# Rows of a mixture-of-experts layer: turned by DMA transposes in fp16 parts instead of on TensorE

## The chip, the cores and the metric

One Trainium2 chip, one of its cores. The metric is the device time of one launch in microseconds (us), median of three runs: 1318.4 us before the change (1317.33 to 1322.51).

## The reference, cut to what matters

The input `x` has 32 batches of 128 rows by 512 columns. First an attention over a context, then a feed-forward layer with a shared expert and 8 routed experts, of which each row takes 2:

```python
x = x + attention(layernorm(x), ctx, ctx, lengths)            # per batch: 8 heads of 16 rows
def ffn(h):                                                   # h = layernorm(x), 4096 rows of 512
    shared = silu(h @ shared_gate_w) * (h @ shared_up_w) @ shared_down_w
    logits = h @ router_w                                     # 8 experts
    top_val, top_idx = top_k(logits, 2)
    probs = zeros.at[rows, top_idx].set(sigmoid(top_val))
    xin = probs.T[:, :, None] * h[None]                       # each expert, its rows
    gate, up = split(einsum('etd,edf->etf', xin, gate_up_w))  # 512 -> 2 x 256
    return shared + einsum('eti,eid->etd', silu(gate) * up, down_w).sum(0)
x = x + ffn(layernorm(x))
```

## The kernel before, in words

Each engine has one program written out in a fixed order; semaphores tie them together. A tile is 128 rows of 512 columns. The attention (`attention`, up to about 742 us of the span) is one stretch over 32 batches, and leaves its result, tile by tile, in DRAM as `x2_dram`. What follows is `feed_forward`, in two parts.

**Router and shared expert.** A loop of 41 steps (`for s in range(B + LEAD)`, B = 32, LEAD = 9). In step s the row tile s is prepared: SyncE has loaded it (`load_x2`, L1079 on), VectorE takes its statistics 4 steps ahead (`norm_stats`, `norm_moments`), GpSimd makes the scale and shift of two tiles at a time (`scale_rows`), ScalarE normalises it to fp32 (`norm`, L1576), TensorE turns it in four 128x128 transposes (`turn`, L1730), ScalarE copies the turned tile from PSUM once as fp32 for the router (`copy_xt`, L1590) and once as fp16 high part (`high_xt`, L1600), VectorE subtracts to get the fp16 low part (`low`, L1352). TensorE then multiplies with the router in fp32 (`router`, L1747). Matrix products with fp16 parts are done as high x high, high x low and low x high (`WHOLE`), 12 matmuls of 512 columns for gate and up (`gate_up`, L1759) and 6 for down (`down`, L1779); the hidden tile between them is turned on TensorE (`turn_hidden`, L1769). The shared expert works on tile s - 9, so the first 9 steps have only turns and router, and the last 9 only the shared expert. Beside this, VectorE picks the two experts of each row (`top`), groups of four tiles are ranked (`choose`, `rank`, `place`), and GpSimd scatters one 16-byte entry per row into a list in DRAM (`list_tokens`, `list_pads`: 64 and 16 indirect DMAs), then reads the list back (`load_list`); each entry holds the row number, the router value, and scale and shift of the row.

SyncE's own queue in a step of this loop: `load_x2(s + 6)` first, then parts of what is left of the attention (`finish`), a load of the experts' down weights, and `write_out(s - 10)`. `load_x2(t)` waits only that x2 is written and that its place among 17 is free, so SyncE runs ahead of the other engines.

**Experts.** 71 tiles of 128 rows, each of one expert. Per tile GpSimd gathers the rows of fp32 `x2_dram` (`gather`, L1288), ScalarE normalises them (`norm_rows`, L1648), TensorE turns them (L1730), ScalarE and VectorE make the parts again, then gate and up (L1838, 12 matmuls), the hidden tile's turn (L1769) and down (L1857, 6 matmuls); ScalarE scales the result (`copy_y`, L1666), and GpSimd adds it to the output in DRAM by an indirect DMA (`add_y`, L1307). `add_y(i)` waits for the addition i - 2, and at tiles where two experts meet for i - 1 too.

## Time and profile before

| | us |
|---|---|
| median of 3 runs | 1318.4 |
| the profiled execution's own time | 1317.2 |
| its span | 1315.5 |
| TensorE busy | 1185.5 (90%) |
| VectorE, ScalarE, GpSimd busy | 896.1, 916.3, 846.5 |
| attention | 0 to about 742 |
| router and shared expert | 742.7 to 970.6 |
| experts on TensorE | 970.6 to 1297.4 |

TensorE's matmuls are pipelined, so the duration of one (379 ns) is longer than the distance of two starts; the time of a group of matmuls is read as the distance from its start to the next group's. A row of the timeline says in brackets how long the engine was idle before it, and what ended that.

### The profile page before, as it was taken

The numbers are of one execution on the slowest core, as the hardware profiler recorded it, in microseconds if no ns is written. First come the engines' busy times: TensorE is split into PE (matmuls) and PEld (weight loads), VectorE is DVE, ScalarE is ACT, GpSimd is POOL, SyncE is SP. The second block draws the span as 40 slices with busy tenths as digits, with TensorE's granted clock in tenths as the row PEclk, the third lists the DMA queues.
The fourth block names the chain that finished last, engine by engine and source line by source line (L and its number), as shares of the span: only waits on it lengthen the run. The fifth ranks groups of instructions, "written<-read, shape, count | busy, mean of one in ns | idle before, by whom it ended". The sixth has DMA issues, their size and how long they took to land.

```text
span 1315.5 us, 27002 instructions
## 1 busy us (share of the span) xinstructions
PE 1185.5 (90%) x9153; PEld 495.4 (38%) x9153; DVE 896.1 (68%) x1412; ACT 916.3 (70%) x1361; POOL 846.5 (64%) x1109
## 2 busy tenths in 40 slices
PE   2888899899999989999999776989999999999994
PEld 0222222222222322232232354645455555555552
DVE  6887899799989989999999364656643333333331
ACT  1686798799989878888888743657245556555562
POOL 6355576876699898999972366467425555555552
PEclk9998999899999989999999867999999999999997
DMA  4387764455555555565643651331136666666673
GB/s 132 93 246 244 210 182 137 138 167 169 154 161 157 164 151 165 162 181 148 189 137 107 191 200 49 96 82 52 62 97 113 126 114 113 124 111 107 123 124 45
DMA packets 129356, 181.72 MB, mean 138 GB/s; under 512 B 29950, under 2 KB 63742, under 8 KB 129224
## 3 DMA queue, kind: packets, MB, share of 16 engines
q1 hardware_dynamic: 110632, 142.26, 36.8%
q0 software_dynamic: 18592, 37.73, 16.2%
q8 instruction: 79, 1.29, 0.4%
q14 instruction: 53, 0.43, 0.1%
HBM read 109.15 MB, written 70.24 MB: 136 GB/s over the span
## 4 chain that ended last, share of the span: by engine, by line
PE 43%; DMA 20%; issue 10%; POOL 10%; ACT 7%; DVE 5%; SPq 4%; POOLq 1%; ACTq 0%; DVEq 0%
PE o_ps L758 16%; DMA out_dram<-f_x,ids_all 16%; PE score_ps L739 8%; PE score_ps L720 8%; PE f_gu_ps L1759 4%; ACT probs L636 3%; PE f_down_ps L1779 2%; DVE neg_max L567 2%; ACT o_sb L643 2%; POOL f_x_first L1288 2%; DMA stack<-nm_rows 1%; PE f_plan_ps L1747 1%; SPq L262 1%; POOL list_dram L1235 1%; PE turn_ps L697 1%
## 5 line engine op out<-in xcount | busy, mean ns | idle before, releaser
L567 DVE TENSOR_REDUCE neg_max<-score_ps 128x2 f32<-128x1024 f32 x512 | 606.8, 1213 | 67.2 <-PE score_ps L720 62.7
L636 ACT ACTIVATE probs<-score_ps 128x1024 f32<-128x1024 f32 x512 | 521.9, 1023 | 97.9 <-PE score_ps L739 90.9
L758 PE MATMUL o_ps<-probs,v_t 128*32 128x256 f32 x4096 | 334.1, 398 | 18.3 <-ACT o_sb L643 16.6
L720 PE MATMUL score_ps<-stack 48*128 48x512 f16 x1024 | 206.2, 399 | 42.0 <-DMA stack<-split_dram 26.7
L739 PE MATMUL score_ps<-stack 50*128 50x512 f16 x1024 | 203.6, 394 | 6.8 <-DMA stack<-nm_rows 5.1
L1307 POOL DMA_INDIRECT out_dram<-f_x,ids_all x71 | 112.3, 1582 | 142.4 <-DMA out_dram<-f_x,ids_all 63.2
L1838 PE MATMUL f_gu_ps<-gate_up,f_xt 128*128 x852 | 195.5, 379 | 0.0
L758 PEld LDWEIGHTS o_ps<-probs,v_t 128*32 128x32 f32 x4096 | 83.0, 108 | 160.9 <-issue 153.1
L1376 DVE TENSOR_TENSOR f_hid_t<-f_ht_ps,f_hid_t 128x256 f16<-128x256 f32 x103 | 43.7, 424 | 127.0 <-ACT f_hid_t L1617 127.0
L739 PEld LDWEIGHTS score_ps<-stack 50*128 50x128 f16 x1024 | 49.2, 93 | 206.9 <-issue 108.8
L1516 DVE SCALAR_TENSOR_TENSOR f_hid<-f_gu_ps,up_scale_all,f_gate 128x256 f32<-128x256 f32 x71 | 34.4, 484 | 121.4 <-ACT f_gate L1657 121.4
L1838 PEld LDWEIGHTS f_gu_ps<-gate_up,f_xt 128*128 128x128 f16 x852 | 83.4, 98 | 84.5
L1857 PE MATMUL f_down_ps<-f_down,f_hid_t 128*128 x426 | 103.5, 379 | 0.6 <-ACT f_hid_t L1617 0.6
L720 PEld LDWEIGHTS score_ps<-stack 48*128 48x128 f16 x1024 | 51.2, 94 | 137.1 <-ACT probs L636 73.1
L1648 ACT ACTIVATE f_xn<-f_x_first,x_shift_all,x_scale_all 128x512 f32<-128x512 f32 x71 | 57.5, 810 | 49.8 <-DMA f_x_first<-x_dram,ids_all 49.5
L1759 PE MATMUL f_gu_ps<-gate_up,f_xt 128*128 128x512 f16 x384 | 90.9, 388 | 0.0
L1657 ACT ACTIVATE f_gate<-f_gu_ps,gate_scale_all 128x256 f32<-128x256 f32 x71 | 33.6, 473 | 80.1 <-PE f_gu_ps L1838 80.0
L1288 POOL DMA_INDIRECT f_x_first<-x_dram,ids_all x71 | 69.5, 978 | 30.4 <-issue 15.8
L1245 POOL DMA_INDIRECT list_dram<-p_entry,p_slot x64 | 62.9, 983 | 25.2 <-issue 17.9
L427 POOL TENSOR_SCALAR nm_scaled<-neg_max 128x16 f32<-128x16 f32 x64 | 16.6, 259 | 95.3 <-DVE neg_max L567 95.3
L1617 ACT ACTIVATE f_hid_t<-f_ht_ps 128x256 f16<-128x256 f32 x103 | 38.6, 375 | 45.2 <-PE f_ht_ps L1769 44.7
L413 POOL TENSOR_SCALAR q_norm<-x_in,moments,q_scale 128x512 f32<-128x512 f32 x31 | 64.3, 2074 | 0.0
(248 smaller groups left out, 1610.7 us busy)
## 6 DMA issues: line engine op xcount, KB each, us to landing
stack<-split_dram SPq DMA_DIRECT2D x384, 64.0 KB, 2.3
split_dram<-split_sb SPq DMA_DIRECT2D x64, 256.0 KB, 3.5
o_dram<-o_sb SPq DMA_DIRECT2D x128, 128.0 KB, 4.0
x_in<-in_x_dram SPq DMA_DIRECT2D x32, 256.0 KB, 3.7
ctx_sb<-in_ctx_dram SPq DMA_DIRECT2D x32, 256.0 KB, 4.0
gate_up<-in_L_ffn_gate_up_w_dram SPq DMA_DIRECT2D x8, 1024.0 KB, 6.5
num<-o_dram SPq DMA_DIRECT2D x32, 256.0 KB
x_again<-in_x_dram SPq DMA_DIRECT2D x32, 256.0 KB
```

Source lines behind the costliest of these rows:

```text
L413: nc.gpsimd.tensor_scalar(q_norm[:, :], x_in[:, p], moments[:, 0:1], q_scale[:, 1:2], ALU.subtract, ALU.mult).then_inc(q_normed, 1)
L567: nc.vector.tensor_reduce(neg_max[:, t % 2, pair // 2, :, column_of:column_of + 1], score_ps[:, (2 * n) % SCORE_RING], AX.X, ALU.max, nega ...
L636: nc.scalar.activation(probs[:, n % PROBS_RING], score_ps[:, slot], ACT.Exp, scale=1.0 / SCORE_SCALE)\
L720: last = nc.tensor.matmul(score_ps[:, (2 * n) % SCORE_RING, half], stack[rows, t % 2, 0, pair, g * P:(g + 1) * P], stack[rows, t % 2, 1, p ...
L739: last = nc.tensor.matmul(score_ps[:, (2 * (n + STEPS) + 1) % SCORE_RING, half], stack[rows, t % 2, 1, pair, g * P:(g + 1) * P], stack[row ...
L758: last = nc.tensor.matmul(o_ps[row:row + SLOT, cols], v_t[:, t % 2, g, 2 * pair + half, :], probs[:, n % PROBS_RING, half, q * L // 2:(q + ...
L1245: G.indirect_dma_start(out=entries, out_offset=bass.IndirectOffsetOnAxis(ap=slot[:, g, k, r:r + 1], axis=0), in_=entry[:, GROUP * g + r, k ...
L1288: G.indirect_dma_start(out=rows_at(i), out_offset=None, in_=x_rows, in_offset=bass.IndirectOffsetOnAxis(ap=keep["ids"][:, i:i + 1], axis=0))\
L1307: G.indirect_dma_start(out=out_rows, out_offset=bass.IndirectOffsetOnAxis(ap=keep["ids"][:, i:i + 1], axis=0), in_=y_at(i), in_offset=None ...
L1759: last = nc.tensor.matmul(gu_ps[:, j % 2], xt[:, j % XT_RING, x_part, c], chunk_16(w16, E * DC + c, w_part), start=(x_part + w_part + c == ...
L1838: last = nc.tensor.matmul(gu_ps[:, j % 2], xt[:, j % XT_RING, x_part, c], w16[:, bass.ds(start, 2 * F)], start=(x_part + w_part + c == 0), ...
L1857: last = nc.tensor.matmul(down_ps[:, j % 2], hid_t[:, j % 2, h_part, c], down_16[:, bass.ds(start, D)], start=(h_part + w_part + c == 0), ...
```

## The change

Rows are no longer turned on TensorE.

- ScalarE normalises a tile to fp32 (`norm_rows`) and copies it as fp16 high part (`high_rows`), VectorE subtracts to get the low part (`low`), all of it in SBUF and untransposed. Both parts lie side by side, 128 x 1024 fp16 (`rows`, a ring of 3).
- SyncE issues a DMA transpose of that tile into `xt_at(t)` (8 blocks of 128 x 128), and a write of the same tile to a new DRAM tensor `rows_dram` (`turn_rows`). This is done two steps ahead of the router (ROW_AHEAD = 2). In SyncE's queue it stands first in a step, and `load_x2(s + 6)` last.
- The first three tiles are prepared by VectorE while the attention ends (`first_rows`), and turned by SyncE before `write_o` of the last batch (`first_turns`).
- The router multiplies with fp16 parts: 12 matmuls of 8 columns; its weights are scaled and split with the others (chunk 39).
- The experts gather split rows from `rows_dram` (the same 2 KB per row) and SyncE turns each gathered tile (`turn_gathered`); ScalarE's and VectorE's work on gathered rows is gone, and the list's entry is 8 bytes instead of 16.
- The shared expert no longer starts 9 steps late: `TILE_AT` gives 23 of its tiles to the first 32 steps, none in 9 of these, and 9 to the last 9 steps. The lag grows from 1 to 9.
- The order within steps: on TensorE `turn_hidden` and `down` go one tile later; on VectorE `low_hidden` and `accumulate` go to the end of a step, `choose` comes ahead of `low`; statistics 5 steps ahead instead of 4.

```diff
-LEAD = 9
-X_RING = 17
+HOLD = 9
+FFN_STEPS = B + HOLD
+SHARED_BY = tuple((s + 1) * (B - HOLD) // B if s < B else s + 1 - HOLD for s in range(FFN_STEPS))
+TILE_AT = tuple(n - 1 if n > (SHARED_BY[s - 1] if s else 0) else None for s, n in enumerate(SHARED_BY))
+X_RING = 18
 X_FIRST = 6
-AHEAD = 4
+AHEAD = 5
+ROW_AHEAD = 2
+ROW_RING = 3
-XT_RING = 10
+XT_RING = 12
+XT_FIRST = 3
+FINISH_AT = (1, 4, 6, 8)
-ENTRY = 4
+ENTRY = 2
...
+    def turned(eng, j):
+        eng.wait_ge(xt_loaded[j % XT_SEMS], 16 * (j // XT_SEMS + 1))
+    def turn_rows(sp, t):
+        if t < XT_FIRST:
+            sp.wait_ge(first_steps, 3 * (t + 1))
+        else:
+            sp.wait_ge(row_low, t - XT_FIRST + 1)
...
+        if t >= XT_RING:
+            sp.wait_ge(gu_done, t - XT_RING + 1)
+        sp.dma_start_transpose(out=xt_at(t), in_=rows[:, t % ROW_RING]).then_inc(xt_loaded[t % XT_SEMS], 16)
+        sp.dma_start(rows_dram[t], rows[:, t % ROW_RING]).then_inc(rows_written[t % ROW_RING], 16)
...
+        def turn_gathered(i):
+            j = B + i
+            sp.wait_ge(gathered[i % G_RING], 16 * (i // G_RING + 1))
+            sp.wait_ge(gu_done, j - XT_RING + 1)
+            sp.dma_start_transpose(out=xt_at(j), in_=gathered_at(i)).then_inc(xt_loaded[j % XT_SEMS], 16)
         sp.wait_ge(before["pv_done"], STEPS * B)
-        for s in range(B + LEAD + 2):
+        for s in range(FFN_STEPS):
+            j = TILE_AT[s]
+            if live(s + ROW_AHEAD) and s + ROW_AHEAD >= XT_FIRST:
+                turn_rows(sp, s + ROW_AHEAD)
+            if s in FINISH_AT:
+                finish(FINISH_AT.index(s))
+            if s % 2 == 0 and live(s // 2, E):
+                sp.dma_start(down_in[:, s // 2], down_w[s // 2].rearrange("(c p) n -> p c n", p=P))\
+                    .then_inc(down_loaded, 16)
+            if j is not None and live(j - 3):
+                write_out(j - 3)
             if live(s + X_FIRST):
                 load_x2(sp, s + X_FIRST)
-            if s % 2 == 1 and s < 8:
-                finish(s // 2)
-            if live(s - 2, E):
...
-            if live(s - LEAD - 1):
-                write_out(s - LEAD - 1)
+        write_out(B - 3)
+        for i in range(TILES):
+            turn_gathered(i)
+            if i in (1, 2):
+                write_out(B - 3 + i)
...
         def low(t):
-            dve.wait_ge(xt_high, t + 1)
-            V.tensor_tensor(xt[:, t % XT_RING, 1], turn_at(t).rearrange("k (c t) -> k c t", c=DC),
-                            xt[:, t % XT_RING, 0], ALU.subtract).then_inc(xt_low, 1)
+            dve.wait_ge(row_high, t - XT_FIRST + 1)
+            V.tensor_tensor(rows[:, t % ROW_RING, D:], xn[:, t % XN_RING], rows[:, t % ROW_RING, 0:D], ALU.subtract)\
+                .then_inc(row_low, 1)
...
-        for s in range(B + LEAD):
-            j = s - LEAD
-            if live(j - 1):
-                low_hidden(j - 1)
-            if live(j - 2):
-                accumulate(j - 2)
+        for s in range(FFN_STEPS):
+            j = TILE_AT[s]
             if live(s + AHEAD) and s + AHEAD >= X_FIRST:
                 norm_stats(dve, s + AHEAD)
             if live(s - 1):
...
+            if r == 0 and 0 <= g < GROUPS_T:
+                choose(g)
+                add_counts(g)
+            if live(s + ROW_AHEAD) and s + ROW_AHEAD >= XT_FIRST:
+                low(s + ROW_AHEAD)
...
-            if live(j):
+            if j is not None:
                 hidden(j)
+                if live(j - 1):
+                    low_hidden(j - 1)
+                if live(j - 2):
+                    accumulate(j - 2)
...
+            for x_part, w_part in WHOLE:
+                for c in range(DC):
+                    last = nc.tensor.matmul(logits_of(t), xt_at(t)[:, x_part * DC + c],
+                                            keep["router_16"][:, w_part, c * E:(c + 1) * E],
...
             if i < TILES:
                 gate_up_expert(i, this)
+                of_last.append(this)
             if i + 1 < TILES:
-                of_next = owner(i + 1)
-                turn(B + i + 1)
-            if i == 0:
-                down(B - 1)
+                this = owner(i + 1)
+            if i <= TILES:
+                turn_hidden(j - 1)
+            if i < 2:
+                down(j - 2)
             else:
-                down_expert(i - 1, of_last)
-            if i < TILES:
-                turn_hidden(B + i)
+                down_expert(i - 2, of_last.pop(0))
```

## Rows read from the trace of the kernel before

**Rows 1.** Stretches: busy us (instructions) by engine, granted clock, DMA share, GB/s
```profile
742.70:778.60 35.90, 24.34 (x123) 20.93 (x124) 21.49 (x101) 17.13 (x29) 16.20 (x24) 0.57 0.80 265
778.60:928.80 150.20, 130.76 (x754) 78.78 (x753) 83.30 (x330) 85.74 (x177) 100.38 (x135) 0.93 0.25 65
928.80:970.60 41.80, 39.95 (x201) 19.21 (x200) 24.81 (x86) 12.50 (x24) 14.31 (x16) 1.00 0.30 96
970.60:1297.40 326.80, 324.12 (x1708) 175.73 (x1705) 114.62 (x215) 188.92 (x353) 173.94 (x135) 1.00 0.62 111
```

**Rows 2.** TensorE in one expert tile: start us, us, line, what
```profile
1103.74 2.75 PE L1838 MATMUL f_gu_ps<-gate_up,f_xt 128*128 x12
1106.33 0.60 PE L1730 MATMUL f_turn_ps<-ident,f_xn 128*128 128x128 f32 x4
1106.77 1.46 PE L1857 MATMUL f_down_ps<-f_down,f_hid_t 128*128 x6
1108.06 0.38 PE L1769 MATMUL f_ht_ps<-ident,f_hid 128*128 128x128 f32 x2
```

**Rows 3.** GpSimd's additions to the output, where two wait for each other
```profile
1128.99 1.59 POOL L1307 DMA_INDIRECT out_dram<-f_x,ids_all  x1 [2.79 <-DMA out_dram<-f_x,ids_all]
...
1134.63 1.58 POOL L1307 DMA_INDIRECT out_dram<-f_x,ids_all  x1 [2.77 <-DMA out_dram<-f_x,ids_all]
...
1137.80 1.59 POOL L1307 DMA_INDIRECT out_dram<-f_x,ids_all  x1 [0.30 <-issue]
```

**Rows 4.** TensorE in one step of router and shared expert, timeline
```profile
828.10 0.95 PE L1747 MATMUL f_plan_ps<-router,f_xt 128*128 128x8 f32 x8
828.91 1.46 PE L1779 MATMUL f_down_ps<-shared_down,f_hid_t 128*128 128x512 f16 x6
...
833.45 0.95 PE L1747 MATMUL f_plan_ps<-router,f_xt 128*128 128x8 f32 x8
```

**Rows 5.** VectorE from a tile's statistics to the next low part, timeline
```profile
821.35 0.68 DVE L1324 BATCH_NORM_STATS2 f_stats<-f_x_first 128x6 f32<-128x512 f32 x1
...
823.00 0.13 DVE L118 COPY f_mark<-f_mark 1x1 f32<-1x1 f32 x1
```

**Rows 6.** The same with `place`, and the length of `choose`, timeline
```profile
815.06 0.68 DVE L1324 BATCH_NORM_STATS2 f_stats<-f_x_first 128x6 f32<-128x512 f32 x1
...
817.70 0.13 DVE L118 COPY f_mark<-f_mark 1x1 f32<-1x1 f32 x1
...
833.84 0.12 DVE L1391 CAST p_which<-f_top_idx 128x8 f32<-128x8 uint32 x1
...
835.19 0.48 DVE L1371 SCALAR_TENSOR_TENSOR f_hid<-f_gu_ps,p_shared_scale,f_gate 128x256 f32<-128x256 f32 x1
```

**Rows 7.** SyncE's queue at the start of the loop, timeline (us: issue)
```profile
745.09 0.89 SPq L1083 DMA_DIRECT2D f_x<-x_dram  x2
...
748.33 0.46 SPq L1111 DMA_DIRECT2D f_down<-in_L_ffn_down_w_dram  x1
...
826.80 0.34 SPq L1102 DMA_DIRECT2D out_dram<-f_x_first  x1
...
830.26 0.32 SPq L1083 DMA_DIRECT2D f_x_first<-x_dram  x1
```

**Rows 8.** DMA loads of x2 (L1083), 808 to 900 us: issue to landing
```profile
DMA to landing us min/median/max: 2.5/3.7/6.2
```

**Rows 9.** DMA queues, 808 to 860 us and 970.6 to 1283 us: packets, MB, share
```profile
q0 software_dynamic: 640, 0.04, 1.3%
...
q0 software_dynamic: 14748, 34.51, 61.9%
```

**Rows 10.** GpSimd's groups, 742 to 971 us: busy, mean ns, idle before
```profile
L1245 POOL DMA_INDIRECT list_dram<-p_entry,p_slot x64 | 62.9, 983 | 25.2 <-issue 17.9 <-DVE p_slot L1423 7.3
L1235 POOL DMA_INDIRECT list_dram<-p_entry,p_pad_slot x16 | 15.3, 958 | 4.9 <-issue 4.9
L1226 POOL TENSOR_TENSOR f_down<-f_d_staged,f_down 128x512 f16<-128x512 f32 x16 | 18.2, 1160 | 2.1 <-ACT f_down L1640 2.0
```

More of the change, by code:

```diff
@@ L915, in later_buffers, with feed_forward @@
         "listed": sb("f_listed", [LIST_TILES, 2, P, ENTRY], F32),
+        "tiles_f": sb("p_tiles_f", [E, 2], F32),
+        "tiles_b": sb("p_tiles_b", [E, P], F32),
+        "ends": sb("p_ends", [P, 2, E], F32),
+        "row_f": sb("p_row_f", [P, 8], F32),
+        "row_u": sb("p_row_u", [P, 2], U32),
+        "owned": sb("p_owned", [P, 3, E], F32),
+        "onehot": sb("p_onehot", [P, 1, E], F32),
+        "vals": sb("p_vals", [P, VALUES, 1], F32),
+        "diagonal": sb("p_diagonal", [P, VALUES, TILES], F32),
+        "wait_f": sb("p_wait_f", [P, TILES + 2], F32),
+        "ids_f": sb("p_ids_f", [TILES, P], F32),
+        "slot_val": sb("p_slot_val", [P, TILES], F32),
+        "prob": sb("p_prob", [P, TILES], F32),
     }
-def feed_forward(nc, ctx, first, later, before, x2_dram, list_dram, down_w, out, keep):
+def feed_forward(nc, ctx, first, later, before, x2_dram, rows_dram, list_dram, down_w, out, keep):
     w16, shared_down_16 = keep["gate_up_16"], keep["shared_down_16"]
     ident, ones_16 = keep["ident"], keep["ones_16"]
-    x_rows = x2_dram.rearrange("b p d -> (b p) d")
+    all_rows = rows_dram.rearrange("b p d -> (b p) d")
     out_rows = out.rearrange("b p d -> (b p) d")
@@ L928, in feed_forward @@
     xn = first["xn"]
-    xt_32 = first["xt_32"]
+    rows = first["rows"]
     stats = first["stats"]
@@ L935, in feed_forward @@
     norms = first["norms"]
-    top_val = first["top_val"]
-    top_idx = first["top_idx"]
+    top_val = later["top_val"]
+    top_idx = later["top_idx"]
     iota_i = first["iota_i"]
@@ L1073, in feed_forward @@
     prob_done = sem("p_prob_done")
-    rows_loaded = [sem(f"e_rows_loaded{k}") for k in range(G_RING)]
+    gathered = [sem(f"e_gathered{k}") for k in range(G_RING)]
     y_done = sem("e_y_done")
@@ L1336, in first_stats, with first_rows @@
             norm_moments(dve, t)
+    def first_rows(dve):
+        for t in range(XT_FIRST):
+            high, low = rows[:, t, 0:D], rows[:, t, D:]
+            dve.wait_ge(rstd_ready, t // 2 + 1)
+            if t >= XN_RING:
+                dve.wait_ge(first_steps, 3 * (t - XN_RING + 1))
+            nc.vector.tensor_scalar(xn[:, t % XN_RING], x2_at(t), norms[:, t, 0, 0:1], norms[:, t, 0, 1:2],
+                                    ALU.mult, ALU.add).then_inc(first_steps, 1)
+            dve.wait_ge(first_steps, 3 * t + 1)
+            nc.vector.tensor_copy(high, xn[:, t % XN_RING]).then_inc(first_steps, 1)
+            dve.wait_ge(first_steps, 3 * t + 2)
+            nc.vector.tensor_tensor(low, xn[:, t % XN_RING], high, ALU.subtract).then_inc(first_steps, 1)
     def vector(dve):
         V = nc.vector
-        invert = before["vector"](dve, {"first_stats": first_stats})
+        invert = before["vector"](dve, {"first_stats": first_stats, "first_rows": first_rows})
         done = [0]
@@ L1758, in gate_up @@
                 for c in range(DC):
[L1759 removed]
+                    last = nc.tensor.matmul(gu_ps[:, j % 2], xt_at(j)[:, x_part * DC + c],
                                             chunk_16(w16, E * DC + c, w_part),
@@ L1859, in down_expert @@
             last.then_inc(down_done, 1)
-        for s in range(B + LEAD):
-            j = s - LEAD
-            if live(s):
-                turn(s)
-            if live(j):
+        for s in range(FFN_STEPS):
+            j = TILE_AT[s]
+            g, r = divmod(s - GROUP, GROUP)
+            if j is not None:
                 gate_up(j)
@@ L1954, in program @@
         later = later_buffers(nc, ctx)
-        engines = feed_forward(nc, ctx, first, later, before, x2_dram, list_dram, down_w, out, keep)
+        engines = feed_forward(nc, ctx, first, later, before, x2_dram, rows_dram, list_dram, down_w, out, keep)
         block = ctx.enter_context(nc.Block())
```

439 lines of the change are left out of this document (193 added, 246 removed).

## Prediction

> **What bounds the kernel now.** I read the stretches of the span first, then TensorE's timeline in each, then what the other engines have to do in time for it. The span, 1315.5 us, is four stretches for this change: the attention to 742.7, not touched but for its last microseconds; the router with the shared expert in two parts, 186.1 us (742.7 to 928.8, steps 0 to 31) and 41.8 us (the last 9 steps); and the experts, 326.8 us to TensorE's last matmul [rows 1]. In the experts TensorE is busy 324.1 of 326.8 us at the full clock level: it is the bound, with 326.8 / 71 = 4.60 us a tile. In the first part of the router it is busy 24.3 + 130.8 of 186.1 us, and in its first 36 us the granted clock is 0.57: there TensorE waits for rows. One step at full pace takes it 833.45 - 828.10 = 5.35 us [rows 4]. The profiled execution took 1317.2 us, 1.2 less than the median 1318.4; sums below are made against 1317.2.
>
> **What goes.** TensorE's turn of a tile takes 1106.77 - 1106.33 = 0.44 us [rows 2]. Of 71 expert tiles that is 31.2 us on the bounding engine. In the shared part the same 0.44 us goes from each step, and the start without the shared expert (35.9 us, of which TensorE works 24.3 [rows 1]) is filled with tiles. ScalarE's and VectorE's work on gathered rows goes too; they are busy 188.9 and 114.6 of 326.8 us [rows 1], so that alone brings nothing. The router's new 12 passes stand against 8 that took 828.91 - 828.10 = 0.81 us together [rows 4]: 1.2 us if each costs the same, 0.4 if fp16 halves them; I take 0.8, no change. A shared step then needs 5.35 - 0.44 = 4.9 us with a shared tile and 0.8 without.
>
> **What comes instead: a loop over SyncE.** This decides my forecast. In the new order SyncE's step s begins with the turn of tile s + 2, which waits for VectorE's low part of tile s + 2, and ends with the load of x2 tile s + 6. VectorE's step s + 1 begins with the statistics of just that tile s + 6, and the low part of tile s + 3 stands behind them in its queue. So each step is a closed ring: low part, turn issued, rows written, load issued, load landed, statistics, next low part. Before, the load stood first and waited for nothing that is late, so its landing was hidden; now it has no step of lead. Queued behind the waiting statistics are the top-2 choice, `place`, `choose`, the low part, and the shared expert's products; for them wait SyncE (turns), GpSimd (scatters) and TensorE (router).
>
> The ring's terms: VectorE from statistics to the end of the low part 823.00 - 821.35 = 1.65 us [rows 5]; `place` in one step of four makes it 817.70 - 815.06 = 2.64, and `choose`, 835.19 - 833.84 = 1.35 us, now stands ahead of the low part in another one [rows 6]: on average 1.65 + 0.25 + 0.34 = 2.24. SyncE: the write of rows 0.46 (as back-to-back issues are), a write of output 0.34 in 16 of the 25 steps and a load of down weights 0.46 in 8, [rows 7]: 0.46 + 0.2 + 0.15 = 0.8. The load from issue to landing 3.7 [rows 8], plus 0.35 because it queues behind the rows' write: at a share of 0.80 the DMA engines moved 265 GB/s [rows 1], so 0.26 MB takes 0.8 us of them, of which 0.46 pass in the issue.
>
> The DMA transpose has no row. From below, its issue costs no less than the shortest plain issue, 0.32 us [rows 7]; from above I take the longest landing of a transfer of a quarter megabyte, 6.2 us [rows 8]. Between them, moved in rows of one block's width (256 bytes) a tile is 1024 packets, 64 on each of 16 engines; the smallest packets here took 0.013 x 52 us x 16 / 640 = 17 ns each [rows 9], so 1.1 us, an estimate that fits the lower end, where the size of data lies. I use 1.1 both for the issue in the ring and for the engines' time. The Trainium skill's page "DMA: Bandwidth & Descriptors", section "Latency and other measured facts", gives 261 GB/s for a transposing DMA, which would be 1.0 us for a tile; no row here shows it, and the sum would stay within 3 us.
>
> The ring is then 2.24 + 0.8 + 4.05 + 1.1 = 8.2 us a step. It holds for the loads of tiles 7 to 31, 25 times. Beside it everything else fits: TensorE's 4.9, and GpSimd's 52 scatters, 16 pads at 0.98 + 0.28 = 1.26 us and 12 low parts at 1.16 [rows 10], some 100 us over the 26 steps from the sixth, 3.8 each. If I am wrong and the ring is not there, GpSimd and TensorE set about 4.9 us a step.
>
> **Sum for steps 0 to 31.** Start: load of tile 6 issued at 745.09 as before [rows 7], landed 4.05 later, and 1.65 on VectorE: 8.1 us after 742.7. Ring 25 x 8.2 = 205. The left-over of the attention in SyncE's queue: two of its four parts issue three DMAs (1.5 us) and wait for one to land (at least 2.5 [rows 8]): 8. Five steps without a load at 4.9, and a rest: 26. Together 247 against 186: 61 us longer. VectorE's new first rows (nine instructions) lie beside the attention's last ones and are done before SyncE is free at 745; at nothing, and if that cover failed it would be their 6 us or so.
>
> **The last 9 steps and the hand-over.** The steps are TensorE's products as before, 41.8 us. But the first gathered turn stands in SyncE behind the write of output tile 29, which waits for the last step's accumulation; transposing and landing, 1.1 + 2.5 to 3.7 us, is then open before TensorE's first expert tile, and turns 2 and 3 stand behind tiles 30 and 31 in the same way, about 1 us each. I put down 6 us (0 to 12).
>
> **Experts.** Less 31.2 us by TensorE. GpSimd's additions: two that wait for each other are 5.64 us apart, others at least 3.17 [rows 3]; 16 x 5.64 + 50 x 3.17 = 249 us, and 66 tiles at 4.16 take 275, so they follow unless a landing grows by 1.6 us. The DMA engines: gather and addition take 0.619 x 312 / 66 = 2.93 us a tile [rows 9]; with 1.1 for the turn 4.0 of 4.16 us, nearly full. Landings will grow and some of the gain goes: I give back 12 us (bounds 0 and all 31, if the turn takes 1.7). So -19. SyncE's turns have five tiles' lead there.
>
> Total: 1317.2 + 61 + 6 - 19 = 1365 us.
>
> **Rivals.** *The load is early enough* (the other side). The place is the same ring; the price is its length. At the least landing (2.5 for 3.7) and the least issue (0.32 for 1.1) the ring is 6.2 us, 50 us less: 1315, no change. The point from which this case decides is thus a ring under 6.2. If the ring doesn't close at all, steps 0 to 31 take 8 + 32 x 4.9 = 165, 21 less than now, and with 31 from the experts and 6 lost the time is 1271. For it: VectorE's loads waited for nothing in the light stretch, and TensorE is hardly ever kept from working in the experts. Against: the order of SyncE's queue, which is in the code. Chance 0.26, mostly between 1271 and 1310.
>
> *The turn is dear and the DMA engines become the bound.* With 3 us a tile the experts take 2.93 + 3 = 5.93 us each, 94 us more than now, the ring 10.1 and steps 0 to 31 108 us more: 1317 + 108 + 6 + 94 = 1525. For it: the engines' share is 0.62 already [rows 1]. Against: nothing in the trace takes that long by size alone. Chance 0.10. The Trainium skill's page "VectorE: DVE Perf Modes", section "The three transpose paths", speaks against the change here: 1309 ns for 128x128 by DMA, 390 by TensorE; eight blocks one after another would be 10.5 us, beyond even this rival; no row here shows whether they overlap.
>
> *The clock.* TensorE would work some 123 of 247 us; in 742.7 to 778.6, with 24.3 of 35.9 us busy, the granted clock was 0.57 [rows 1], near the lower level, 1.2 of 2.4 GHz. A step with a shared tile then takes up to 9.8 us, over the ring; the 9 steps without have slack, but up to 1.6 us in some 18 steps add 29: 1394. Chance 0.12.
>
> *Nothing moves*, the ring's cost and the experts' gain cancelling: 0.04. My forecast itself, 1335 to 1385: 0.48. A difference of 0.5% (6.6 us) is about what a measurement of this kernel can tell from none. Faster 0.26, same 0.04, slower 0.70. The likeliest case's own range is 1335 to 1385; with the cases of the other sign and the clock the range is 1290 to 1430, which leaves out the ringless case's lower part and the dear turn.
>
> **What would show it.** In the changed kernel's steps 1 to 26 VectorE's statistics should wait for the load of x2, some 4 us each, with steps about 8 us apart; SyncE's issue of a turn gives the unknown directly. In the experts a tile should take 4.2 to 4.4 us, with the DMA share over 0.8. I am wrong if the statistics wait for nothing, if the steps are under 6.2 us apart, or if the experts take longer than 4.60 us a tile.

## The result: 1600.2 us, 21% slower, and where the time went

The changed kernel took 1600.22 us (median of 4 runs, 1591.45 to 1624.51), the kernel before 1319.27 beside it: a ratio of 1.2107, interval 1.2055 to 1.2158. The ratio leaves out the slowest of the four, which took over 1.5% longer than the fastest. I had said slower, but 1365 us and at most 1430. The profiled execution took 1595.7 us; its span is 1594.0. The stretches of the changed kernel (steps 0 to 31, the last 9 steps, the experts), columns as in [rows 1]:

```profile
739.50:1050.10 310.60, 138.86 (x861) 63.91 (x858) 97.39 (x418) 80.13 (x155) 103.32 (x145) 0.70 0.53 112
1050.10:1115.30 65.20, 43.48 (x194) 20.12 (x192) 28.43 (x85) 17.81 (x35) 28.18 (x28) 0.86 0.38 73
1115.30:1571.70 456.40, 340.45 (x1426) 154.70 (x1427) 59.34 (x144) 100.64 (x212) 172.36 (x134) 0.87 0.72 119
```

Steps 0 to 31 take 310.6 us where [rows 1] have 186.1, the last 9 steps 65.2 for 41.8, the experts 456.4 for 326.8. (Step 32 begins at 1050.1 us, with the gate and up of its shared tile behind the last router pass. The expectations of the experiments put the end of step 31 at 1066 us, 326.5 us after the start; that is two steps too late.) In the experts TensorE, busy 324.1 of 326.8 us before, is now busy 340 of 456, at a granted clock of 0.87, and the DMA engines' share is 0.72: no engine is full, so waits set the time.

**The ring over SyncE is there.** The chain of waits, two turns of the ring (start us, us, what, without pieces of 0.05 us and less; "SPq" is SyncE's queue; L1129 the turn, L1130 the write of rows, L1141 and L1157 the writes of output and loads of down weights, L1383 the statistics, L1425 the low part):

```profile
888.69 1.26 SPq L1129
890.00 0.56 SPq L1130
890.61 0.43 SPq L1141
891.15 2.95 DMA f_x_first<-x_dram
894.12 0.69 DVE f_stats L1383
...
895.26 0.60 DVE f_rows L1425
895.88 1.24 SPq L1129
897.17 0.89 SPq L1130
898.11 0.43 SPq L1157
898.64 9.15 DMA f_x_first<-x_dram
907.82 0.69 DVE f_stats L1383
```

This answers to [rows 5] and [rows 7]: the turn is issued (1.26 us), the load of x2 behind it lands after 2.95 us, then statistics and low part. The next load takes 9.15 us, and nothing in the ring says why. The groups of the profile's page say the same in total (busy us, mean ns, idle before and its cause):

```profile
L1383 DVE BATCH_NORM_STATS2 f_stats<-f_x 128x6 f32<-128x512 f32 x20 | 13.9, 694 | 155.0 <-DMA f_x<-x_dram 155.0
L1383 DVE BATCH_NORM_STATS2 f_stats<-f_x_first 128x6 f32<-128x512 f32 x12 | 8.1, 679 | 37.9 <-DMA f_x_first<-x_dram 37.9
L1860 PE MATMUL f_gu_ps<-gate_up,f_xt 128*128 x636 | 177.8, 439 | 92.1 <-DMA f_xt<-f_x_first 92.1
```

VectorE waited 193 us for loads of x2, and in the experts TensorE for the turns. For the length of a step I take the first and the last start of a turn, tiles 3 and 31, which lie 28 steps apart. The first line below is that of the turns (L1129); the second is how long the loads of x2 (L1101) issued between 760 and 1000 us took to land:

```profile
L1129 SPq DMA_TRANSPOSE f_xt<-f_rows x23: 1237/1239/2195, 750.5 to 1043.6; - x23
DMA to landing us min/median/max: 2.7/5.0/10.9
```

(1043.6 - 750.5) / 28 = 10.5 us a step, and loads land after 2.7 to 10.9 us, where [rows 8] have 2.5 to 6.2.

**The experts have a second ring.** GpSimd's timeline (L1366 adds a tile's result to the output, L1347 gathers), and TensorE's gate and up of the same time:

```profile
1199.23 1.58 POOL L1366 DMA_INDIRECT out_dram<-f_x,ids_all  x1 [2.48 <-ACT f_x L1710]
1201.12 0.98 POOL L1347 DMA_INDIRECT f_x_first<-rows_dram,ids_all  x1 [0.30 <-issue]
1205.38 1.59 POOL L1366 DMA_INDIRECT out_dram<-f_x,ids_all  x1 [3.29 <-ACT f_x L1710]
1207.28 0.98 POOL L1347 DMA_INDIRECT f_x_first<-rows_dram,ids_all  x1 [0.30 <-issue]
...
1200.11 2.76 PE L1860 MATMUL f_gu_ps<-gate_up,f_xt 128*128 x12 [1.88 <-DMA f_xt<-f_x_first]
1206.66 2.76 PE L1860 MATMUL f_gu_ps<-gate_up,f_xt 128*128 x12 [2.27 <-DMA f_xt<-f_x_first]
...
1217.62 2.76 PE L1860 MATMUL f_gu_ps<-gate_up,f_xt_first 128*128 x12 [2.59 <-DMA f_xt_first<-f_x_first]
```

The gather of tile i + 5 is issued behind the addition of tile i, and that waits (3.29 us) until ScalarE has tile i's result. TensorE makes it (`down`) only behind the gate and up of tile i + 2. So the gather has a lead of three tiles, not five. With n for the tile whose gate and up start at 1200.11: the addition of tile n - 2 is issued at 1205.38, the gather of tile n + 3 at 1207.28, then gather and turn have to land (medians 4.6 and 4.5 us), and TensorE waits for that turn until it can start gate and up of tile n + 3 at 1217.62. That is 17.5 us for three tiles; over all tiles (1569.0 - 1115.3) / 70 = 6.48 us each, with 4.60 before.

In the kernel before the queue of GpSimd has the same order, but `down` came one tile after gate and up. There the lead was four. The change itself took one tile off it, by `down_expert(i - 2)` in place of `down_expert(i - 1)`.

### The profile page after: what moved, and what is told of

It reads as the page before. It is cut to its first block, busy times and chain, and to the rows that moved or that the text cites. A ratio compares the mean times of both kernels' runs of the same rounds, so it can differ in the third digit from the quotient of the medians.

```text
span 1594.0 us, 26130 instructions
## 1 busy us (share of the span) xinstructions
PE 1187.3 (74%) x8859; PEld 440.9 (28%) x8868; DVE 842.6 (53%) x1338; ACT 811.3 (51%) x1182; POOL 849.2 (53%) x1113
## 4 chain that ended last, share of the span: by engine, by line
PE 31%; DMA 25%; issue 16%; POOL 8%; SPq 7%; DVE 6%; ACT 5%; POOLq 1%; ACTq 0%; DVEq 0%
PE o_ps L765 13%; DMA out_dram<-f_x,ids_all 9%; DMA f_x<-x_dram 7%; PE score_ps L746 6%; PE score_ps L727 6%; ACT probs L644 3%; SPq L1129 2%; PE f_gu_ps L1860 2%; DMA f_x_first<-x_dram 2%; POOL f_x_first L1347 2%; DVE neg_max L573 1%; ACT o_sb L651 1%; POOL list_dram L1305 1%; DMA f_x_first<-rows_dram,ids_all 1%; SPq L263 1%
## 5 line engine op out<-in xcount | busy, mean ns | idle before, releaser
L1366 POOL DMA_INDIRECT out_dram<-f_x,ids_all x71 | 112.4, 1583 | 279.8 <-ACT f_x L1710 207.5
L1860 PE MATMUL f_gu_ps<-gate_up,f_xt 128*128 x636 | 177.8, 439 | 92.1 <-DMA f_xt<-f_x_first 92.1
L1860 PEld LDWEIGHTS f_gu_ps<-gate_up,f_xt 128*128 128x128 f16 x636 | 69.2, 109 | 193.4 <-issue 142.1
L1223 POOL TENSOR_SCALAR f_base<-f_moments 128x2 f32<-128x2 f32 x16 | 3.3, 204 | 177.3 <-DVE f_moments L1389 177.3
L1383 DVE BATCH_NORM_STATS2 f_stats<-f_x 128x6 f32<-128x512 f32 x20 | 13.9, 694 | 155.0 <-DMA f_x<-x_dram 155.0
L1347 POOL DMA_INDIRECT f_x_first<-rows_dram,ids_all x71 | 69.4, 977 | 28.9 <-issue 20.1
L1860 PE MATMUL f_gu_ps<-gate_up,f_xt_first 128*128 x216 | 58.7, 430 | 28.5 <-DMA f_xt_first<-f_x_first 28.5
L1710 ACT ACTIVATE f_x<-f_down_ps,y_scale_all 128x512 f32<-128x512 f32 x71 | 48.8, 687 | 55.1 <-PE f_down_ps L1879 55.1
L1783 PE MATMUL f_gu_ps<-gate_up,f_xt 128*128 128x512 f16 x276 | 74.5, 427 | 0.0
```

The source lines that it names most:

```text
L1347: G.indirect_dma_start(out=gathered_at(i), out_offset=None, in_=all_rows, in_offset=bass.IndirectOffsetOnAxis(ap=keep["ids"][:, i:i + 1], ...
L1366: G.indirect_dma_start(out=out_rows, out_offset=bass.IndirectOffsetOnAxis(ap=keep["ids"][:, i:i + 1], axis=0), in_=y_at(i), in_offset=None ...
L1710: nc.scalar.activation(y_at(i), down_ps[:, (B + i) % 2], ACT.Copy, scale=keep["y_scale"][:, i:i + 1])\
L1783: last = nc.tensor.matmul(gu_ps[:, j % 2], xt_at(j)[:, x_part * DC + c], chunk_16(w16, E * DC + c, w_part), start=(x_part + w_part + c == ...
L1860: last = nc.tensor.matmul(gu_ps[:, j % 2], xt_at(j)[:, x_part * DC + c], w16[:, bass.ds(start, 2 * F)], start=(x_part + w_part + c == 0), ...
```

## Experiments

The times below are medians. "Last router pass" is the start of TensorE's last router matmul, 1048.5 us in the changed kernel and 927.2 in the kernel before; "a tile" is the distance of two expert tiles on TensorE. Ratios are to the kernel before. The code is shortened to the lines that matter.

### Both rings, one at a time and together

e1 moves the load to the head of SyncE's step, as the kernel before has it. e2a and e2b issue the gather ahead of the addition, one and two tiles earlier. e3 is e1 with e2b.

```diff
 # e1, SyncE                              # e2b, GpSimd
+    load_x2(sp, s + X_FIRST)             +for i in range(G_RING): gather(i)
     turn_rows(sp, s + ROW_AHEAD)          for i in range(TILES):
     ...                                  +    if i + G_RING < TILES: gather(i + G_RING)
-    load_x2(sp, s + X_FIRST)                  add_y(i)
```

> The load of x2 tile s + 6 is put first in SyncE's step again, ahead of the turn of tile s + 2; nothing else is changed. Theory A (the ring over SyncE: low part, turn issued, rows written, load issued and landed, statistics): the ring opens, VectorE's statistics no longer wait for the load, steps 0 to 31 fall from 326.5 us to about 180 (5 to 6 us a step), the time from 1600 to about 1455. Theory B (it is the transposes themselves, by DMA engine time and landing, that make a step 10.5 us long): steps 0 to 31 stay over 300 us, the time over 1575.

> In the experts GpSimd issues gather i + 5 ahead of addition i instead of behind it; the gather then stands one addition earlier, 4 expert tiles ahead of its use instead of 3. Theory A (a ring of latencies: matmuls of tile i + 2, result, addition issued, gather landed, turn landed, matmuls of tile i + 5, together 17.5 us in the trace, now over 3 tiles): 17.5 / 4 = 4.4 us a tile instead of 6.4, the time about 1457. Theory B (DMA engines: gather and addition 2.94 and the turn 1.75 us of all 16 engines a tile): 4.7 us a tile, about 1478. Theory C (the turn's landing or SyncE's issue is the bound): stays over 6 us a tile, over 1570.

> Six gathers ahead of the loop and gather i + 6 ahead of addition i: the use is 5 tiles later. Theory A alone (ring of 17.5 us): 3.5 us a tile, so TensorE's 4.1 binds, the time about 1436. Theory B (DMA engines' time 4.69 us a tile): no better than with a lead of 4, 4.7 us a tile, about 1478. Theory C: stays over 1570.

> Load of x2 first in SyncE's step, and gathers 5 tiles ahead of their use. If the two rings are two separate causes, their gains add: with 145 us for the first and 122 to 164 for the second the time is 1290 to 1333, against 1319 before the change. If one hides behind the other or the DMA engines are the common bound, the sum is over 1400.

Measured: e1 1516.6 us (1.1495, 1.1289 to 1.1701), e2a 1496.1 (1.134), e2b 1461.6 (1.1078, 1.1018 to 1.1138), e3 1379.5 (1.0456, 1.0418 to 1.0494). The lines of TensorE's gate and up in the experts, one fence for each kernel, e2a and e2b:

```profile
L1860 PE MATMUL f_gu_ps<-gate_up,f_xt x636: 379/379/634, 1114.2 to 1465.3; 128*128 x159
```

```profile
L1860 PE MATMUL f_gu_ps<-gate_up,f_xt x636: 379/379/634, 1110.8 to 1435.1; 128*128 x159
```

So 6.48, 5.02 and 4.63 us a tile at a lead of 3, 4 and 5. Lead times tile is 19 and 20 us for the first two, nearly the same, as a ring of latencies gives; at a lead of 5 it is 23, and the DMA engines' share in the experts is 0.99, so there something else already holds the tile. None of the theories has both numbers: A alone asked for 4.4 and 4.1, B for 4.7 twice. The lead of 4, that of the kernel before, gives 5.02 us and not 4.60, so the tile that the change took off the lead is the larger part of the loss. The rest I put down to the second DMA in the chain; no run takes it away at that lead. The two edits add up (1600.2 - 83.6 - 138.6 = 1378.0; e3 has 1379.5). But e1 was to give 1455 if the order was all of the loss in the steps, and gave 1516.6. In e3 the last router pass comes at 967.0 us, 40 later than in the kernel before, and the first expert tile at 1032.4, 62 later.

### Is it the transpose?

In e3 the DMA engines look full in the steps. The stretch 760 to 960 us of e3, and of the kernel before:

```profile
760.00:960.00 200.00, 111.03 (x720) 52.87 (x720) 88.59 (x380) 65.93 (x131) 96.64 (x136) 0.75 0.96 148
```

```profile
760.00:960.00 200.00, 172.90 (x959) 103.48 (x959) 115.43 (x461) 98.87 (x203) 122.28 (x162) 0.90 0.30 88
```

The last two numbers of a line are the DMA engines' share and GB/s. A share of 0.96 at 148 GB/s, while the kernel before reached 265 GB/s at 0.80 in [rows 1]. (The share adds up the times of all packets; in e8 it is 1.06, so packets overlap in it.) My theory was the transposes. e4 puts plain copies of the same size in their place in the changed kernel, e5 in e3, e6 does it in pieces of 256 bytes, e7 in e3's experts. In these four the rows concerned stay unturned, so only times are read.

```diff
-sp.dma_start_transpose(out=xt_at(t), in_=rows[:, t % ROW_RING])
+sp.dma_start(xt_at(t), rows[:, t % ROW_RING].rearrange("p (c k) -> p c k", c=2 * DC))
```

> The changed kernel with each of the 32 turns of steps 0-31 made a plain copy of the same 256 KB from SBUF to SBUF (rows not turned: logits and outputs are without meaning, so the expert stage is not read; only steps 0-31 and the shared tiles are). Theory A (a transpose takes several us of all 16 DMA engines, and loads of x2 behind it in the queue land late): loads land in some 3 us again, the step falls from 10.5 us to the 8.2 us of my ring, and the last router pass, at 1048 us in the changed kernel, comes at about 985. Theory B (a transpose costs the engines what a copy does; the ring is long for another reason): the last router pass stays at 1040-1050.

> e3_both (loads first, gathers two tiles earlier) with each turn of steps 0-31 made a plain copy of the same size (same part without meaning as before). In e3_both the DMA engines are 95% busy in 760-961 us at 147 GB/s and the last router pass is at 967. Theory A (the transposes fill the engines: 29.4 MB of this queue at the 370-400 GB/s that the kernel before moved in 760-780 us is 77 us, the other 110 us belong to 26 transposes, 4.2 us each): the share falls to about 0.45-0.6, the last router pass comes at 900-930. Theory B (the engines wait for something else): share and time as in e3_both, 0.9 and over, 955-970.

> As e5_both_copy_steps, but the copy is made of 1024 pieces of 256 bytes (two DMAs of every second block), about the packets that a transpose shows here (some 1,100 of 256 bytes on average). If the price of the turn is that of its many small packets: last router pass 955-970 and the DMA share 0.9, as e3_both. If it is the transposing itself: as e5_both_copy_steps, 900-930 (plus up to 0.6 us of issue a step).

> e3_both with the turns of the 70 gathered tiles made plain copies of the same size (the experts' products are of rows that are not turned, routing and shared part are whole). In e3_both the DMA engines are 99% busy in 1040-1340 us and a tile takes 4.55 us. Theory A (the experts have become bound by the DMA engines there, through the transposes): share falls to 0.75-0.85, a tile takes the 4.2 us of TensorE's own busy time (278.2 us in 300 us, 65.9 tiles), the whole is 1379 - 0.33 x 70 = 1356. Theory B (TensorE is the bound, the full engines only look so): 4.5-4.6 us, 1375-1382.

Last router pass: e4 1046.9 (1048.5 in the changed kernel), e5 968.0 and e6 987.9 (967.0 in e3). e5's share in 760 to 960 us is 0.78, down from 0.96, yet no time is won. So Theory A fell in the steps: putting a copy in the turn's place makes them no shorter. e6 is later than both of its theories allow and has one more issue in each step; it decides nothing. In the experts Theory A held. e7's stretch, to be read against e3's below it:

```profile
1058.00:1340.00 282.00, 279.11 (x1360) 136.33 (x1358) 56.17 (x137) 96.83 (x203) 167.30 (x130) 1.00 0.85 188
```

```profile
1040.00:1340.00 300.00, 278.20 (x1334) 134.80 (x1332) 55.19 (x135) 94.90 (x199) 165.91 (x129) 0.99 0.99 174
```

With copies TensorE is busy 279 of 282 us and a tile takes (1345.3 - 1050.7) / 70 = 4.21 us; with transposes the DMA engines are at 0.99 and it takes 4.55. e7's whole (1373.6, where Theory A had 1356) is only 6 us better because its router pass came 18 us later than e3's (984.9) with the same code in the steps. I have no cause for that. It shows how far the steps can scatter: a difference under some 18 us in one router pass is not evidence.

### Latency, or the queue's throughput?

e8 issues the loads two steps earlier still (tile t at step t - 8). e9 cuts the turns of tiles 12 to 31 to 64 bytes a partition. e10 is both. e11 is e8 with the loads and the output writes on ScalarE's queue.

```diff
-load_x2(sp, s + X_FIRST)
+for t in range(X_FIRST, B):                                         # e8
+    if s == max(0, {29: 22, 30: 23, 31: 25}.get(t, t - 8)): load_x2(sp, t)
+sp.dma_start(xt_at(t)[:, 0, 0:32], rows[:, t % ROW_RING, 0:32])     # e9, t >= 12
```

> e3_both with the load of x2(t) issued at the head of step t-8 instead of t-6 (t=29, 30, 31 at steps 22, 23, 25, where their slots come free). In e3_both VectorE's statistics waited 83.7 us for 16 of these loads between 760 and 960 us, and loads landed a median of 8 to 10 us after their issue, up to 16. Theory L (what is left of the loss in steps 0-31 is latency: a late load stops the rows, and so the next load): the last router pass, 967 us in e3_both, comes at 900-930, the whole 1310-1345. Theory T (the queue passes some 150 GB/s in these steps whatever the order, and that is the bound): last router pass 955-975, the whole 1370-1385.

> e3_both with the turns of tiles 12 to 31 cut to 64 bytes a partition (the TensorE then multiplies what the buffers held before: logits without meaning; only steps 0-31 are read). 20 x 256 KB less pass the queue. Theory T: at 150 GB/s that is 35 us less, last router pass at 925-940. Theory L (latency of the loads alone, which a turn's price does not set): 955-970.

> Both edits, e8 and e9. T: as e9, 925-940. L: as e8, 900-930; if each does a part, 880-910 (the steps of the kernel before took 186 us, which from 747 us on would be a last router pass at 930).

> e8_loads_lead8 with the loads of x2 and the writes of out issued by ScalarE, on its own DMA queue, at the head and the end of its steps (both wait only for things long done); turns, rows and down weights stay on SyncE's. About 13 of the 29 MB of 760-960 us change queue; nothing is taken away. Theory Q (one queue passes some 150 GB/s here, as DMAs of reads, writes and turns follow each other in it): two queues pass more, the last router pass, 964.8 in e8, comes at 900-935 and the whole at 1310-1345. Theory M (the 16 engines or the memory behind them are the bound, share 1.06 in e8): last router pass 955-975, the whole 1365-1385.

| | last router pass | whole, us | ratio |
|---|---|---|---|
| before | 927.2 | 1319 | 1 |
| e3 | 967.0 | 1379.5 | 1.0456 |
| e8 | 964.8 | 1372.7 | 1.0409 (1.0299 to 1.0518) |
| e9 | 957.3 | 1365.9 | 1.0357 |
| e10 | 941.4 | 1348.2 | 1.0223 |
| e11 | 968.5 | 1392.7 | 1.0535 (1.0475 to 1.0594) |

In e8 VectorE's wait for x2 (`f_x<-x_dram`, 740 to 1070 us) fell from 80.9 to 19.2 us, and the last router pass hardly moved: the waits went over to the turns. Latency alone (L) was wrong, and so was one queue's limit (Q): e11 even comes out 20 us above e8, over Theory M's range, though the two intervals overlap. But T did not hold either: e9 was to come at 925 to 940 and came at 957.3, inside L's range, and e10's 941.4 is outside all three. Fewer bytes helped only when the loads were early (e8 to e10: 23 us, little over the scatter seen in e7). It still looked like a ceiling near 150 GB/s.

### The volume alone, in the kernel before

e12 adds as many bytes as the change does to the kernel before (as a plain copy and a write, with no transpose), e13 half of them.

```diff
+sp.dma_start(later["extra"][:, s % 3], x2_at(s))   # e12, e13: 256 KB within SBUF, each step
+sp.dma_start(extra_dram[s], x2_at(s))              # e12: 256 KB to DRAM, each step
```

> The kernel before with two more DMAs a step of steps 0-31, as the change adds: a copy of x2(s), 256 KB, into a spare SBUF buffer, and a write of the same 256 KB into DRAM (16.8 MB in all, nobody reads either). The kernel before moves 17.6 MB in 760-960 us and takes 5.8 us a step. Theory V (volume: these steps pass some 150 GB/s and no more): some 33 MB would take 220 us instead of 200, so +20 to +40 us in all, share near 1, time 1340-1360. Theory O (volume is no matter, it is the order and the waits of the changed kernel that hold the queue): within 5 us of before, 1315-1325, with a rate of 160 to 180 GB/s in the same window.

> The same with the SBUF copies alone (8.4 MB more). Theory V: some 26 MB in these 200 us, 130 GB/s, just under what the changed kernel passed: 0 to +15 us, 1319-1335. Theory O: 1315-1325. Against e12 it tells whether writes to DRAM weigh more than copies within SBUF.

e12: 1326.7 us, ratio 1.0063 (1.004 to 1.0085); e13: 1323.3, 1.0025 (1.0003 to 1.0046). e12's queues in 760 to 960 us, and e8's (packets, MB, share):

```profile
DMA packets 20228, 32.84 MB, mean 164 GB/s; under 512 B 4424, under 2 KB 4424, under 8 KB 20212
...
q1 hardware_dynamic: 17525, 32.14, 55.6%
```

```profile
DMA packets 43043, 29.75 MB, mean 149 GB/s; under 512 B 32086, under 2 KB 32086, under 8 KB 43031
...
q1 hardware_dynamic: 40983, 29.53, 102.8%
```

More bytes than in e8 with half the share, for 0.6% of time. e12 lies 2 us over Theory O's range and far below Theory V's, and its 164 GB/s is what O asked for; e13 fits both. The ceiling at 150 GB/s fell. The same bytes are slow in the changed kernel, with copies for transposes too (e5), so something in it that no run had touched makes them so.

### The list's entries

The change also shortened each list entry that GpSimd scatters into DRAM from 16 bytes to 8. e15 puts e8 back to 16 (two words of zero added), e16 moves `rows_dram` in memory instead, and e17 makes entries of 16 bytes the only edit of the changed kernel.

```diff
-ENTRY = 2
+ENTRY = 4
+        nc.vector.memset(entry[:, :, :, 2:ENTRY], 0.0)
```

> e8_loads_lead8 with the entries of the experts' lists 16 bytes as in the kernel before, not 8 (the two further words are zero and nobody reads them). Theory E (scattering entries of 8 bytes holds up the memory for other transfers): the DMA share of 760-960 us, 1.06 in e8, falls to 0.6 to 0.8, the last router pass from 964.8 to 910-940, the whole from 1372.7 to 1320-1350. Otherwise: 960-970 and 1367-1380.

> e8_loads_lead8 with a tensor of 1.3 MB, never used, declared between x2_dram and rows_dram, so that a tile's rows no longer lie a whole 8 MB from its x2. Theory D (writes of rows and loads of x2 meet in the same places of the DRAM): share below 0.8, last router pass 910-945. Otherwise, or if the compiler places it elsewhere anyway: 960-970, which would not exclude D.

> The changed kernel with list entries of 16 bytes and nothing else. If my sum of the ring over SyncE was right (2.24 + 0.8 + 4.05 + 1.1 = 8.2 us a step) and only the landing of the loads was wrong because of the entries, the step falls from 10.5 to 8.0-8.6 us, the last router pass comes at 980-1000 in place of 1048, and the whole takes 1530-1555. If the order of the step alone made the 10.5 us: 1040-1048 and 1590-1600. The experts stay near 6.5 us a tile in both.

e15: 1323.4 us, ratio 1.006 (1.0032 to 1.0088), 49 us less than e8 and inside all three ranges of Theory E. Its line of TensorE's router, its queue and its stretch in 760 to 960 us:

```profile
L1771 PE MATMUL f_vals_ps<-router,f_xt x156: 166/167/190, 752.3 to 914.9; 128*128 128x8 f16 x156
...
q1 hardware_dynamic: 41307, 31.09, 71.8%
...
760.00:960.00 200.00, 148.34 (x932) 70.39 (x931) 115.09 (x450) 86.81 (x173) 125.52 (x164) 0.86 0.74 159
```

The last router pass moves from 964.8 to 914.9 us, and queue q1 moves more bytes (31.09 for 29.53 MB) with less of the engines' time (71.8 for 102.8%). The first scatter is issued at 781.3 us in e8. From 765 to 781 us, ahead of it, e8 and e15 move 256 and 269 GB/s, nearly the same. From 800 to 860 us, with the scatters under way, they part, e8 first:

```profile
800.00:860.00 60.00, 29.46 (x178) 12.79 (x179) 21.14 (x89) 11.07 (x20) 28.87 (x40) 0.77 1.22 134
```

```profile
800.00:860.00 60.00, 44.07 (x287) 20.00 (x285) 37.30 (x157) 27.79 (x61) 39.41 (x59) 0.84 1.01 180
```

e16, measured beside e15 and with entries of 8 bytes, took 1371.3 us (1.0413) with a pass at 955.2. So e15's gain isn't one of its round of measuring; on its own theory e16 decides nothing, as its expectation says. e17: 1557.1 us (1.1791, 1.1707 to 1.1875), the last router pass at 1011.0, 37.5 us earlier, and the first expert tile at 1066.8, 48.5 earlier. All its turns, and its loads' landing between 760 and 1000 us:

```profile
L1129 SPq DMA_TRANSPOSE f_xt<-f_rows x23: 1237/1239/2152, 754.7 to 1006.0; - x23
DMA to landing us min/median/max: 2.7/3.0/7.3
```

The median landing is 3.0 us in place of 5.0, and a step (1006.0 - 754.7) / 28 = 9.0 us in place of 10.5. That lies between the two ranges of its expectation: the entries are a part of the steps' excess, not all of it. So scattering 8 bytes at a time holds up the other transfers of these steps. It holds up the scatters too: before GpSimd reads the list back it waits for the last of them to land, 12.9 us in the changed kernel (first line) and 2.6 in e17 (second):

```profile
POOL f_listed L1315 <- DMA list_dram<-p_entry,p_slot: 12.9, 1, 12.9
```

```profile
POOL f_listed L1315 <- DMA list_dram<-p_entry,p_slot: 2.6, 1, 2.6
```

e3 and e8 have 10.9 and 10.8 us there, e15 and the kernel before 2.5 and 4.3. That is why in e17 more is won by the first expert tile than by the last router pass.

That it is the length of the entries is shown by e15 and e17, one edit each. The edit also doubles the distance of two entries in DRAM; no run tells the bytes written from their spacing. Why the memory behaves so is not shown: in the rates of single microseconds the slow ones (under 100 GB/s with busy engines) lay beside no particular instruction of any engine. The Trainium skill's page "DMA: Bandwidth & Descriptors", section "Specifications", says that below 512 B a transfer does a read-modify-write. By that rule entries of 8 and of 16 bytes are alike; no run here shows the read-modify-write, and what was measured is the difference of the two, 49 us (e8 to e15).

### One part of the change alone

e14 is the kernel before with the router on fp16 parts; TensorE turns as before, the entries keep 16 bytes.

```diff
-for c in range(DC): matmul(logits_of(t), xt_32[:, t % 2, c], keep["router"][:, c])      # early in the step
+for x_part, w_part in WHOLE:                                                            # at its end
+    for c in range(DC): matmul(logits_of(t), xt[:, t % XT_RING, x_part, c],
+                               keep["router_16"][:, w_part, c * E:(c + 1) * E])
```

> The kernel before with one part of the change alone: the router multiplies the fp16 parts of the turned rows (12 passes of fp16 at the end of a step, behind the low part, in place of 8 passes of fp32 early in it), and ScalarE's fp32 copy of the turned rows goes. TensorE turns the rows as before, the experts are untouched. TensorE is busy 172.9 of 200 us in 760-960 us of the kernel before, and the router is 38.5 us of its busy time in all; 32 x 0.33 = 10.6 us take its place, so 28 us of TensorE's time go. Theory P (TensorE bounds these steps): 15 to 28 us faster, 1291-1305. Theory R (the chain turn, high part, low part, router, top-2 now passes through VectorE's low part and bounds the step): 1315-1335.

1308.2 us, ratio 0.9928 (0.9893 to 0.9963): 12 us less than the kernel before beside it, outside both ranges, between Theory P's and Theory R's. The router's line of the kernel before and of e14 (busy us, mean ns, idle before):

```profile
L1747 PE MATMUL f_plan_ps<-router,f_xt 128*128 128x8 f32 x256 | 38.5, 278 | 24.4 <-ACT f_xt L1590 15.1 <-DVE p_pad_slot L1432 3.7 <-DVE p_slot L1423 3.2
```

```profile
L1748 PE MATMUL f_plan_ps<-router,f_xt 128*128 128x8 f16 x384 | 14.7, 168 | 16.3 <-DVE f_xt L1356 16.3
```

24 us of TensorE's router work went, and the first expert tile starts at 961.6 us, 9.0 earlier. The rest went into waits: up to the first expert tile TensorE is idle for 45.8 us (173.1 busy of 218.9), where it was 32.9 (195.1 of 227.9). The router's own waits did not grow, 16.3 for 24.4 us; but all 16.3 are now the one that Theory R names, for the low part.

## Why the prediction was wrong

The direction was right, the size was not: 1600 for 1365 us. Of the 235 us of difference some 149 are the experts' (456.4 for 308), 64 those of steps 0 to 31 (310.6 for 247) and 17 those of the last 9 steps (65.2 for 48).

**Experts, the largest miss: "SyncE's turns have five tiles' lead there".** The lead is three: I counted the buffers and not what GpSimd has queued ahead of the gather. That `add_y(i)` waits for a result two tiles late stood in the code, and that it had been one tile in the kernel before stood in the diff. It cost (6.48 - 4.60) x 70 = 132 us against the kernel before, where I had a gain of 19; e2b took back 139. Before, the lead was four, and the gathered rows only passed ScalarE and TensorE's turn, not a second DMA. With a lead of four and the second DMA (e2a) a tile takes 5.02 us.

**Experts, the DMA engines: the turn at 1.1 us.** In 1116 to 1550 us the turns' queue took 27.0% of 434 us for 67 turns (and two output writes), 1.75 us of all engines each. With 2.93 us for gather and addition [rows 9], nearly as measured (44.7% of 434 us, 65 tiles: 2.98), that is 4.7 us a tile and not 4.0 "of 4.16". So without the ring the experts are held by the DMA engines (e3: 4.55 us a tile, share 0.99) and the -31.2 us of TensorE are given back almost whole, as my bound had it ("all 31, if the turn takes 1.7"). 4.2 us came only with copies (e7). In the ring the issue takes 1.24 us for my 1.1: near enough, though that one figure could serve for both issue and engines' time was a guess, and for the engines' time it failed.

**Steps 0 to 31: the mechanism right, its size not.** The ring stands where I put it and e1 takes back 84 us. But 8.2 us a step was 10.5, and 247 us were 310.6. The term that failed is the load at 4.05 us: loads landed after 2.7 to 10.9, and the statistics waited 7.1 us each time (155.8 us, 22 times, in 760 to 1000 us) for my "some 4". A part of that (1.5 us a step, 43 us in the whole, e17) are the 8-byte entries. What still lies over my sum is 0.8 us a step: in e17 the issue of rows takes 0.56 to 1.1 for my 0.46, the turn 1.24 for 1.1, and some loads still take 5 to 7 us (the statistics wait 5.3 us on average).

**What I left out.** The entry's size stands in the diff and in my own text, and the sum has no term for it, not even bounds. It was an edit "at nothing" that I didn't write down as one, so I never asked what it runs beside: 80 scatters in the very steps in which SyncE's loads must land in time. It is worth 43 us in the changed kernel and 49 in e8, some 10 of them in the last 9 steps.

**The router at 0.8 us.** 14.6 us of TensorE for 32 passes in the changed kernel (four groups of L1769: 6.0, 4.6, 2.7, 1.3), 0.46 each, near my lower bound of 0.4 ("if fp16 halves them"), against 38.5 / 32 = 1.2 before: a mis-sized term on the safe side, hidden here, and worth 9 to 12 us on its own in e14.

**The last 9 steps** took 65.2 us; I had 41.8 + 6. Of my 6 us for the first gathered turn 4.7 came (`f_xt<-f_x_first`). What the sum had at nothing is the expert list: TensorE waits 6.3 us for VectorE's counts of the last rows, 1.1 for the tiles' ends and 9.7 for the row numbers of the list that is read back. The last of these is under 0.5 us with entries of 16 bytes (e17); the first two stay, and no run tests what makes them.

**The rivals.** "The load is early enough" is out: the statistics waited 193 us. "The turn is dear" had the engines as the bound at 3 us a turn; they are it at 1.75, but only once the ring is gone (e3). Its 1525 us are the nearest of all my cases to the result, and by luck: the turn did not take 3 us. "The clock": 0.70 in the steps and 0.87 in the experts, while TensorE was busy 138.9 of 310.6 and 340 of 456 us. It comes with the waits: in e3, with no edit of TensorE's work, it is 0.99 in the experts, and TensorE's busy time a tile falls from 340.45 / 71 = 4.8 to 278.2 x 4.55 / 300 = 4.2 us. What it costs the steps by itself no run shows. My sign for being wrong, "if the experts take longer than 4.60 us a tile", did show it.

Of the 281 us 277 come back: GpSimd's order 137 (e1 to e3), SyncE's order 84 (e1), loads earlier 7 (e8, within its interval), entries 49 (e8 to e15). e15 stands 0.6% over the kernel before. Its first expert tile starts at 970.7 us, as before (970.6): the last router pass is 12 us earlier, and the last 9 steps lose that again. A tile takes (1286.6 - 970.7) / 70 = 4.51 us, where TensorE's own 4.60 - 0.44 would be 4.16, with a DMA share of 0.94 in the experts; there the turn's cost to the DMA engines eats most of what TensorE gained.

## What to carry to other kernels

A lead is not the number of buffers: it is counted from the instruction behind which the issue stands in its queue, to the use, less what that instruction itself waits for. An edit of another engine's order can shorten it unseen, as `down` one tile later did here. Where an engine's work is turned into a DMA, its latency must be added to every such count. A load that waits for nothing late belongs at the head of an in-order queue. And each line of a diff gets a term with two bounds, small scatters too: what they cost the other transfers can be more than what they cost themselves. A DMA share near 1 is no proof of a full memory: e12 moved more bytes than e8 at half the share.

## What the runs showed of the hardware

- Scattering 8 bytes an entry in place of 16 (64 scatters of tokens and 16 of pads, 128 entries each) made the other transfers of 200 us slow: 29.5 MB with 102.8% of the engines' time (e8), against 31.1 MB with 71.8% (e15). The last scatters landed 9 to 13 us after GpSimd was ready to go on with 8 bytes (after, e3, e8, e16), 2.5 to 4.3 us with 16 (before, e15, e17).
- A DMA transpose of 128 x 1024 fp16 in SBUF: 1.24 us of issue on SyncE, 1.75 us of the 16 engines beside gathers and additions (e3: 41.0% of 240 us for 53 turns, 1.86), landing at a median of 4.4 to 5.0 us in e3's experts. The plain copy of the same 256 KB (e7): 0.46 us of issue, 17.1% of 240 us for 59 copies and one output write, 0.7 us, landing 3.9.
- The Trainium skill's page "VectorE: DVE Perf Modes", section "The three transpose paths", gives 1309 ns for a 128 x 128 block by DMA. Eight blocks one after another would be 10.5 us, an estimate from that page's figure; eight landed in 4.4 to 5.0 us here (e3), so in one DMA their times do not add up.
